# Moving the turned attention result of five chunks from the ring of two PSUM banks to the ring of five

**Trace summary.** One profiled execution on the slowest core, in us unless ns is written; L12 is line 12 of the kernel. 1 busy time (PEld: TensorE's weight loads), 2 busy tenths in 40 slices (PEclk: granted clock), 3 DMA queues, 4 the chain that ended last, 5 costly groups with the idle time before them and its releaser, 6 DMA issues.

```text
span 778.6 us, 13776 instructions; the slowest of 8 cores (774.8 to 778.6 us)
## 1 busy us (share of the span) xinstructions
PE 730.1 (94%) x4694; PEld 276.8 (36%) x4694; DVE 585.4 (75%) x1475; ACT 496.8 (64%) x979; POOL 260.0 (33%) x288
## 2 busy tenths in 40 slices
PE   6999989999999999999999999999788998999994
PEld 2254233333333333333333333333212124555542
DVE  5766879998989989999889989898657673111024
ACT  2222249998988988998989889888546772101010
POOL 3112233443345534455346444374222420000000
PEclk9999999999999999999999999999768899999998
DMA  6434454654435545355344444433111100000001
GB/s 154 106 111 126 133 147 135 164 159 128 147 113 156 158 131 154 106 155 145 116 134 137 144 138 124 145 87 103 54 53 51 52 2 1 2 1 1 1 15 26
DMA packets 33877, 78.13 MB, mean 100 GB/s; under 512 B 13396, under 2 KB 15680, under 8 KB 33808
## 3 DMA queue, kind: packets, MB, share of 16 engines
q1 hardware_dynamic: 33808, 77.25, 35.4%
HBM read 74.31 MB, written 0.77 MB: 96 GB/s over the span
## 4 chain that ended last, share of the span: by engine, by line
PE 57%; DVE 33%; issue 6%; ACT 3%; POOL 1%; POOLq 0%; DVEq 0%; ACTq 0%
DVE pA L989 17%; PE pB L884 11%; PE pO L731 10%; DVE pB L1030 9%; PE pB L716 7%; PE pB L677 5%; PE pA L606 4%; PE pB L495 3%; DVE cm L989 3%; PE pO L495 2%; PE pB L689 2%; PE pB L701 2%; PE pB L565 2%; ACT E L1262 1%; PE pO L825 1%
## 5 line engine op out<-in xcount | busy, mean ns | idle before, releaser
L1262 ACT ACTIVATE E<-pB 125x500 f32<-125x500 f32 x576 | 316.9, 597 | 64.8 <-PE pB L716 63.9
L989 DVE CUSTOM_DVE_ANT_0 pA<-pA,M 125x500 f32<-125x500 f32 x472 | 311.8, 692 | 15.2 <-PE pA L606 14.6
L1030 DVE SCALAR_TENSOR_TENSOR pB<-pB,MT 125x500 f32<-125x500 f32 x268 | 182.7, 698 | 40.8 <-PE pB L677 39.3
L716 PE MATMUL pB<-FQ,FO 49*128 49x500 f16 x576 | 202.7, 386 | 5.7 <-DVE pB L1030 5.6
L606 PE MATMUL pA<-FO,FS 49*128 49x500 f16 x472 | 180.9, 384 | 6.3 <-DVE cm L989 3.3
L1252 ACT ACTIVATE pB<-pB 125x500 f32<-125x500 f32 x308 | 177.9, 599 | 13.6 <-PE pB L677 8.1
L677 PE MATMUL pB<-FS,FO 49*128 49x500 f16 x576 | 158.6, 392 | 3.1 <-ACT E L1262 2.6
L1426 POOL TENSOR_SCALAR M<-A 125x1000 bf16<-125x1000 f32 x72 | 73.7, 1024 | 256.2 <-PE pB L716 165.2
L731 PE MATMUL pO<-E,VA 125*17 125x500 f32 x1152 | 155.9, 614 | 2.2 <-ACT OT L1234 1.4
L701 PE MATMUL pB<-MT,ident 61*125 61x500 bf16 x308 | 106.8, 401 | 0.1
L689 PE MATMUL pB<-MT,ident 64*125 64x500 bf16 x308 | 95.6, 382 | 1.5 <-ACT pB L1252 1.4
(11 more groups left out here) (155 smaller groups left out, 491.7 us busy)
## 6 DMA issues: line engine op xcount, KB each, us to landing
A<-in_adj SPq DMA_DIRECT2D x72, 437.5 KB
AT<-in_adj_turned SPq DMA_DIRECT2D x72, 437.5 KB
A<-in_adj SPq DMA_DIRECT2D x72, 50.8 KB
AT<-in_adj_turned SPq DMA_DIRECT2D x72, 50.8 KB
FO<-FO SPq DMA_DIRECT2D x12, 95.7 KB
FS<-FS SPq DMA_DIRECT2D x10, 95.7 KB
X<-in_x SPq DMA_DIRECT2D x2, 375.0 KB
out<-H SPq DMA_DIRECT2D x6, 125.0 KB
```

Of the source, the lines that this page charges most:

```text
L716: mm(bank_b(v)[:, 0:C], FO[rows_of(h % 2), h // 2, P * i:P * i + 128], FQ[rows_of(h % 2), k % 2, h // 2, :], start=False, stop=True, skip_ ...
L989: v.tensor_tensor_reduce(pu, pu, M16[:, q % 3, C * a:C * a + C], 1.0, LOWEST, ALU.add, ALU.max, cm[:, t % CM_TILES, h, 2 * jp + a:2 * jp + ...
L1030: v.scalar_tensor_tensor(out=pu, in0=pu, scalar=0.0, op0=ALU.max, in1=MT[:, e % RING, i % 2, :], op1=ALU.add).then_inc(relu_done, 1)
L1262: nc.scalar.activation(place_e(r), bank_b(r)[0:P, 0:C], ACT.Exp, scale=0.2).then_inc(exp_done, 1)
```

**Timings so far.**

- time, median of 3 runs: 778.83 us
- time of the profiled execution: 780.42 us
- its span, slowest core: 778.6 us
- spans of the eight cores: 774.8 to 778.6 us
- PE busy: 730.1 us (94%)
- DVE busy: 585.4 us (75%)
- ACT busy: 496.8 us (64%)
- GpSimd busy: 260.0 us (33%)
- chain that ended last: PE 57%, DVE 33%, issue 6%, ACT 3%, GpSimd 1%

**Task.**

```python
def _L0_gnn_ref(h, a, kernel, attention_kernel, attention_kernel_2, bias):
    feats = jnp.einsum('bnf,hfo->bhno', h, kernel)
    f_self = jnp.einsum('bnf,hfd->hbnd', h, attention_kernel)
    f_other = jnp.einsum('bnf,hfd->hbdn', h, attention_kernel_2)
    a_h = a[None]
    scores = jnp.einsum('hbnd,hbdm->hbnm', f_self, f_other)
    masked = a_h * scores
    masked = jnp.where(masked >= 0, masked, 0.2 * masked)
    masked = masked / jnp.sqrt(jnp.float32(ATT))
    masked = masked + jnp.where(a_h == 0, jnp.float32(-1000000000.0), jnp.float32(0.0))
    attn = jax.nn.softmax(masked, axis=-1)
    attn = attn * jnp.where(a_h == 0, jnp.float32(0.0), jnp.float32(1.0))
    ...
    node_features = jnp.einsum('bhnm,bhmo->bhno', attn, feats)
    ...
x = _layernorm(x + _L0_gnn_ref(x, adj, ...), axis=-1)
x = _layernorm(x + _L1_gnn_ref(x, adj, ...), axis=-1)
```

**Modification.** The result of chunks 0 to 4 no longer takes a place among the halves in `pA`. It takes a place of its own among the items in `pB`, behind the fifth item of the same round, and every item after it moves one place on; the one turned last (chunk 5) stays in `pA`. The wait for a free bank of `pB` is now `free_b`, which knows of the results among the items. ACT takes one exponential more before it copies the result. At the start, GpSimd writes its constants in another order, DVE's first wait asks for fewer of them, and PE's first wait for all of them moves behind the first six projections. The constant 1.0 in two maxima gets a name.

```diff
+TAKEN = 1.0
@@ ring()
-        at = GROUP_HEADS * (CHUNK_STEPS * (c + 1) + 3) + LEAD_HALVES
-        extra[at + 4] = ("result", c, 0)
+        if c == NC - 1:
+            extra[GROUP_HEADS * (CHUNK_STEPS * (c + 1) + 3) + LEAD_HALVES + 4] = ("result", c, 0)
...
+RESULT_ITEM = tuple(GROUP_HEADS * (CHUNK_STEPS * (c + 1) + 3) + 4 for c in range(NC - 1))
+
+def place_b(u):
+    return u + sum(u > i for i in RESULT_ITEM)
...
-        N_IDENT = 16
+        N_LOW = 7
+        N_IDENT = N_LOW + 9
...
         def bank_b(u):
-            return pB[:, u % B_BANKS, :]
+            return pB[:, place_b(u) % B_BANKS, :]
+
+        def result_bank(c):
+            if c < NC - 1:
+                return pB[:, (place_b(RESULT_ITEM[c]) + 1) % B_BANKS, :]
+            return ring_bank(("result", c, 0))
...
             def turn_result(c):
-                ring_free(("result", c, 0))
+                if c < NC - 1:
+                    free_b(place_b(RESULT_ITEM[c]) + 1)
+                else:
+                    ring_free(("result", c, 0))
                 pe.wait_ge(ot_done, c + 1)
                 apart(pe)
                 for t in range(CT):
-                    last = nc.tensor.transpose(ring_bank(("result", c, 0))[0:P, 128 * t:128 * t + 128],
+                    last = nc.tensor.transpose(result_bank(c)[0:P, 128 * t:128 * t + 128],
                                                OT[:, P * t:P * t + P], ident[:, :])
                 last.then_inc(result_turned, 1)
@@ events_after(j)
-                if since == 3 and k >= 1 and at == 4:
+                if since == 3 and k == NC and at == 4:
                     turn_result(k - 1)
...
+            def free_b(place):
+                before = place - B_BANKS
+                for c, i in enumerate(RESULT_ITEM):
+                    if before == place_b(i) + 1:
+                        pe.wait_ge(result_placed, c + 1)
+                        return
+                pe.wait_ge(exp_done, before - sum(before > place_b(i) for i in RESULT_ITEM) + 1)
...
@@ scores_b(u)
-                        pe.wait_ge(exp_done, v - B_BANKS + 1)
+                        free_b(place_b(v))
                     mm(bank_b(v)[:, 0:C], ...).then_inc(sm_full, 1)
                     begun["scores"] += 1
+                    if v in RESULT_ITEM:
+                        turn_result(RESULT_ITEM.index(v))
...
@@ PE, start
-            pe.wait_ge(ident_step, N_IDENT)
             for e in range(len(FIRST)):
                 make(e)
+            pe.wait_ge(ident_step, N_IDENT)
...
@@ DVE, start
-            dve.wait_ge(ident_step, N_IDENT)
+            dve.wait_ge(ident_step, N_LOW)
...
@@ ACT, place_result(c)
-                   ring_bank(("result", c, 0))[0:P, :]...
+                   result_bank(c)[0:P, :]...
...
@@ ACT, group(g)
                 exp_b(u)
                 exp_b(u + 1)
+                exp_b(u + 2)
                 result_in(g)
-                exp_b(u + 2)
...
@@ GpSimd, start
             g.memset(ident[:, :], 0.0).then_inc(ident_step, 1)
             g.memset(low[:, :], 0.0).then_inc(ident_step, 1)
-            g.memset(root[:, :], -0.5).then_inc(ident_step, 1)
-            ...
+            pool.wait_ge(ident_step, 2)
+            g.affine_select(out=ident[:, :], ...).then_inc(ident_step, 1)
+            (the four memsets of low, each behind the one before)
             g.memset(FO[0:KR, :, N:NP], 0.0).then_inc(ident_step, 1)
             g.memset(FS[0:KR, :, N:NP], 0.0).then_inc(ident_step, 1)
-            (affine_select and the memsets of low stood here)
             ...
             g.memset(Z[:, :, :, :, :].rearrange("p k t s c -> p (k t s c)"), 0.0).then_inc(ident_step, 1)
+            g.memset(root[:, 0:1], -0.5).then_inc(ident_step, 1)
```

More of the change, by code:

```diff
@@ L976, in lead_maximum @@
                 pu = lead_bank(n)[0:P, :, 0:C]
-                v.tensor_tensor_reduce(pu, pu, M16[:, q % 3, :].rearrange("p (a c) -> p a c", a=2), 1.0, LOWEST,
+                v.tensor_tensor_reduce(pu, pu, M16[:, q % 3, :].rearrange("p (a c) -> p a c", a=2), TAKEN, LOWEST,
                                        ALU.add, ALU.max, cm[:, t % CM_TILES, h, 2 * jp:2 * jp + 1]
@@ L988, in half_maximum @@
                 pu = ring_bank(("half", j, 0))[0:P, 0:C]
-                v.tensor_tensor_reduce(pu, pu, M16[:, q % 3, C * a:C * a + C], 1.0, LOWEST, ALU.add, ALU.max,
+                v.tensor_tensor_reduce(pu, pu, M16[:, q % 3, C * a:C * a + C], TAKEN, LOWEST, ALU.add, ALU.max,
                                        cm[:, t % CM_TILES, h, 2 * jp + a:2 * jp + a + 1]).then_inc(max_done, 1)
@@ L1241, in place_result @@
                 cp(ON[:, :, :, :],
-                   ring_bank(("result", c, 0))[0:P, :].rearrange("p (t h v) -> p t h v", t=CT, h=H)[:, :, :, 0:V]
+                   result_bank(c)[0:P, :].rearrange("p (t h v) -> p t h v", t=CT, h=H)[:, :, :, 0:V]
                    ).then_inc(result_placed, 1)
@@ L1393, in _ @@
             g.memset(low[:, :], 0.0).then_inc(ident_step, 1)
-            g.memset(root[:, :], -0.5).then_inc(ident_step, 1)
+            pool.wait_ge(ident_step, 2)
+            g.affine_select(out=ident[:, :], in_=ident[:, :], compare_op=ALU.not_equal, fill=1.0, base=0,
+                            pattern=[[-1, 128]], channel_multiplier=1).then_inc(ident_step, 1)
+            g.memset(low[0:D, 1:2], -1.0).then_inc(ident_step, 1)
+            pool.wait_ge(ident_step, 4)
+            g.memset(low[32:64, 0:1], -1.0).then_inc(ident_step, 1)
+            pool.wait_ge(ident_step, 5)
+            g.memset(low[96:128, 0:1], -1.0).then_inc(ident_step, 1)
+            pool.wait_ge(ident_step, 6)
+            g.memset(low[64:64 + D, 1:2], -1.0).then_inc(ident_step, 1)
+            pool.wait_ge(ident_step, 7)
             g.memset(FO[0:KR, :, N:NP], 0.0).then_inc(ident_step, 1)
             g.memset(FS[0:KR, :, N:NP], 0.0).then_inc(ident_step, 1)
[L1397 to L1408, removed]
             for which in range(2):
```

**Outcome.** Run time stayed within half a per cent, up by 0.43%.

Over 20 runs each, the kernel before took 779.61 us and the changed kernel 781.62 us; these are medians. The ratio 1.0043 (95% interval 1.0027 to 1.0059) is that of the means, 783.05 to 779.67 us, without the one execution of each in the chip's slower state (804.02 and 793.69 us). It is larger than the ratio of the medians, 1.0026, because five of the changed kernel's runs took 787.8 to 788.2 us. The forecast was 773.8 us, so the change went the other way.

What follows compares the result with a forecast made beforehand. With DVE, ACT and PE nearly full, how fast banks come free was taken to set the pace. Four turns 4.8 us plus start 0.8 minus tail 0.6 gave 5.0 us off 778.8: 773.8 us, between 770.8 and 777.4.

Steps and rivals of the forecast that it cites:

- A turn costs 2.10 us, 8.4 us over four: Main stretch: a round turning a result takes 9.11 us against 7.01, so 2.10 us per turn, 8.4 over four.
- What stays of it would be 0.9 us: Four main-stretch turns: 0.67 us of PE's work plus a fifth of a microsecond for waiting scores remain; each returns 1.2 us.
- The way to the other side: Turns: scores waiting one exponential longer put 0.59 us bubbles into ACT at three or four items a turn, ending near 780.5 us.
- The start would give 0.8 us: Start: PE no longer awaits the clearing of Z and could begin at 4.87 us, not 6.09; 0.8 of 1.2 us counted.
- The tail would lose 0.6 us: Tail, fifth turn: the ring of five carries everything and the copy follows a late exponential, costing about one exponential, 0.6 us.

**Why the prediction was wrong.**

The main cause of the slower time: in four rounds PE got one new wait of 1.19 us, for an exponential that ACT reaches late. It gave back the whole gain of each turn (the turn round is 9.28 us against 9.11), and in 9 of 32 turn rounds the granted clock of TensorE fell to its lower level behind it, which adds 1.4 or 2.8 us to the core that it strikes; the time is that of the slowest core. With the results of the first four chunks put back in the ring of two and everything else left as changed, the kernel took 776.94 us, with turn rounds of 9.11 us and no fall, so the loss lies in these four turns. With that exponential moved ahead of one ReLU and nothing else touched, the kernel took 775.96 us instead of 781.62 us (779.5 to 780.0 us before the change), with turn rounds of 8.77 us and the fall in 1 of 32.

**A turn costs 2.10 us, 8.4 us over four: held.** A round without a turn takes 7.0 us, with one 9.11 us, on every core before the change. But the prediction laid the whole price on the ring of two, and of the 2.10 us PE stands idle for only 1.06 us; in the rest it is busy, in either ring.

**What stays of it would be 0.9 us, made of 0.67 us of PE's own work and 0.2 us for one bank less: this step failed.** What stays is 9.28 - 7.00 = 2.28 us, made of 1.19 us of waiting and 1.09 us in which PE is busy. So both terms were too small: PE's own work by 0.4 us (the prediction counted the four transposes alone; what the rest is was not followed up), and the bank by 1.0 us, which is the larger error. On that term: the prediction had said that the four scores behind the turn each wait for an exponential one item later, and priced that at less than one exponential (0.59 us), as if ACT took one exponential after the other. In ACT's order three other instructions stood ahead of the one that counts: the copy of the result and the ReLUs of the two items whose scores PE had just written. From the end of the third exponential to the end of the next one pass 2.28 us on ACT (218.68 to 220.96 us on core 2), and PE waits for 1.19 us of them, with the maxima of the other ring held up behind it because PE works in order. The price of a bank less is read from the consumer's instruction order: which instruction frees the bank that is now needed, and what stands in front of it.

**The way to the other side named a bubble in ACT at three or four items, about 780.5 us: near the place, but not the mechanism.** There was one wait, on PE and at one item, and it alone would have made the four turns a wash (0.7 us worse). The rest is the clock, which the prediction did not think of.

**The clock.** PE's longest single wait in the turn round was 0.95 us before the change, and the granted clock stayed at 1.00 there in 32 of 32 turn rounds (four on each of eight cores). Lengthening and shortening the wait by ACT's work alone (one exponential ahead of a ReLU; the result copied once, twice or four times), with PE's instructions unchanged, gave low clocks in 1 of 32 turn rounds at 0.68 us, 9 at 1.19, 18 at 1.27 and 26 at 1.85 us. A wait of 1.35 us made in the other ring, with the turn where it was before the change and the result copied six times, gave 25 of 32, and 0 without the extra copies. Whether the longest wait or the sum of the waits that lie close together matters is open: that last round also keeps the wait of 0.95 us, 2.40 us of idle time in all, and its 25 falls fit either measure, between the 18 at 1.27 us and the 26 at 1.85 us or beside the latter. The Trainium skill (TensorE: Matmul & The Clock Gate, Part 1) describes a gate with two levels that follows how busy TensorE has been; these traces agree, with 1.00 ahead of the wait and 0.51 over the six microseconds behind it on one core. Which of several cores with the same wait loses its clock is not told by anything read here. Each count comes from one profile, so 18 against 9 is weaker evidence than the ends of the row, and the one fall behind 0.68 us, beside none behind 0.95 us, fits no sharp limit on the wait alone.

**The start would give 0.8 us: right in sign, too small.** On the slowest cores of the two profiles PE's first matmul came at 5.16 us instead of 6.09, now released by the landing of the input. Alone, the reordered start took 778.31 us against 780.02 us, 1.7 us less (1.5 us in the means). There the first matmul came 1.2 us earlier in the mean of the cores, the whole of what the prediction thought possible at most. Near 102 us the lead over the kernel before was still 1.2 us, and near 121 us it was 1.5 us. Between these two points PE becomes faster. Before the change the same matmul of 500 columns lasts, on core 2 (the first line is its busy times by stretch):

```profile
90.00:113.00 23.00, 18.13 (x64) 6.39 (x63) 19.89 (x46) 7.00 (x13) 5.76 (x6) 1.00 0.53 141
...
113.59 0.62 PE L606 MATMUL pA<-FO,FS 49*128 49x500 f16 x1
...
117.06 0.37 PE L606 MATMUL pA<-FO,FS 49*128 49x500 f16 x1
```

On core 1 of the changed kernel, in the low stretch behind the wait of 1.19 us, the same matmul reads:

```profile
223.57 0.62 PE L624 MATMUL pA<-FO,FS 49*128 49x500 f16 x1
```

So PE runs at its lower clock up to some 115 us too, although the profile's granted clock reads 1.00 there, and the moment of the rise differs from core to core: in the changed kernel one core has the short matmuls from 105.9 us on, the others from 114.5 us or later. That the extra 0.3 us come from this moment is read from the traces, not isolated by a run.

**The tail would lose 0.6 us: wrong in sign.** The tail became 1.9 us shorter in the mean of the cores. Moving the fifth turn alone, on top of the reordered start, took 1.4 us off the time (778.31 to 776.94 us). The prediction looked at the ring that the result enters and not at the one that it leaves. In the ring of two, a place is free when the user two places back is done. With the result between them, the turned nodes had to wait for the second bound, which DVE inverts late; without it they follow the first bound, long done. The timeline of core 0, before the change:

```profile
602.01 1.07 PE L635 MATMUL pA<-ident,X 125*128 125x125 f32 x4 [1.53 <-DVE inverse L963]
```

and with the change:

```profile
598.76 0.65 PE L656 MATMUL pA<-ident,X 125*128 125x125 f32 x4
```

The wait of 1.53 us is gone, and so is the fall of the clock in it, which all eight cores had before and none has now: core 0's busy times by stretch before the change,

```profile
600.00:602.00 2.00, 0.48 (x2) 0.11 (x2) 1.93 (x6) 1.20 (x3) 0.00 (x0) 0.93 0.00 0
602.00:604.00 2.00, 1.99 (x12) 0.84 (x12) 0.99 (x3) 0.00 (x0) 0.00 (x0) 0.50 0.00 0
```

and with it:

```profile
600.00:602.00 2.00, 1.28 (x13) 0.29 (x13) 1.38 (x5) 0.59 (x1) 0.00 (x0) 1.00 0.00 0
602.00:604.00 2.00, 2.00 (x15) 0.36 (x15) 1.81 (x4) 1.97 (x4) 0.00 (x0) 1.00 0.03 8
```

With the start alone reordered, the wait of 1.53 us is still there on all eight cores; with the fifth turn moved as well it is gone on all eight. So the fifth turn's move removed it. The gap between the GpSimd masks around it, 18.6 to 20.0 us on all eight cores before, is 16.5 us on all eight after, 2.8 us less in the mean, more than the tail gained. The eight rounds ahead of that gap took 0.9 us more in the mean, over cores that lie 5 us apart and more; whether the predicted loss of 0.6 us is in there is not shown.

**What to carry to other kernels.**

When a tile moves from one ring of buffers to another, write down for both rings who now waits for whom: in the ring it enters, each later user needs the buffer freed one step later, and the cost is whatever the freeing engine does ahead of that step; in the ring it leaves, a pair may become independent. If the new wait falls behind work that can be done later, reorder the freeing engine in the same change: here, one exponential ahead of one ReLU took the time from 781.62 to 775.96 us. On a dense TensorE, look at waits of about a microsecond inside one round, which the total idle time of the kernel hides (PE was busy 94% before and after), and read the granted clock of every core, since falls on a few of eight cores are enough to set the time. When a change is priced, compare the engine's busy time in the round with the round's length: only the idle part can be won by another ring.

**What the runs showed of the hardware that was not expected.**

- ACT copies of 125 x 272 elements last 0.39 us each, but start 0.28 to 0.29 us apart when they follow one another, so doubling such a copy adds less than its duration.
- On one core the profile's granted clock reads 1.00 from 90 to 113 us, where a matmul of 500 columns lasts 0.62 us; at 117 us the same matmul lasts 0.37 us. Its length tells the clock where the column does not.
